# The order of TensorE's work within a step of a two-layer LSTM loop

### Which function is being tuned?

```python
def step(carry, x_t):
    new_carry = []
    x = x_t
    for l, (w_ih, w_hh, bias) in enumerate(layer_params):
        h, c = carry[l]
        gates = x @ w_ih.T + h @ w_hh.T + bias
        i_g, f_g, g_g, o_g = jnp.split(gates, 4, axis=-1)
        i_g = jnp.exp(i_g)
        f_g = jnp.exp(f_g)
        g_g = jnp.tanh(g_g)
        o_g = jax.nn.sigmoid(o_g)
        c = f_g * c + i_g * g_g
        h = o_g * jnp.tanh(c)
        new_carry.append((h, c))
        x = h
    return (tuple(new_carry), x)
...
proj_out = jax.nn.gelu(lstm_out @ proj_w.T + proj_b, approximate=False)
x = proj_out + input_seq
```

### Which lines change?

ScalarE's list gets layer 0's activations ahead of the copy of layer 1's state. On TensorE `layer1` is split in an input part and a recurrent part. A step was: layer 0's recurrent part, layer 1's turn, layer 1's input and recurrent parts, extras, layer 0's turn, the next input product of layer 0. It becomes: layer 0's recurrent part, layer 1's input part, layer 1's turn, the next input product of layer 0, layer 1's recurrent part, extras, layer 0's turn. The number of products and turns is the same.

```diff
--- before.py
+++ after.py
@@ -856,11 +856,11 @@
             keep_state0(0)
             weight_magnitudes(2)
             for t in range(1, T):
+                lstm_act(0, t + 1)
                 if t >= 2:
                     keep_state1(t - 2)
                 if t + 2 < WP:
                     weight_magnitudes(t + 2)
-                lstm_act(0, t + 1)
                 if t >= 5 and t % 2:
                     last_norm((t - 5) // 2)
                 lstm_tanh(0, t + 1)
@@ -1642,15 +1642,17 @@
                 e.wait_ge(hT_ready[0], t)
                 products(0, 1, h0T[:, (t - 1) % 2], False, True).then_inc(l_sum[0], 1)
 
-            def layer1(t):
+            def input_part1(t):
                 e.wait_ge(hT_ready[0], t + 1)
                 if t:
                     e.wait_ge(l_pre[1], t)
                     products(1, 2, h0T[:, t % 2], True, False)
-                    e.wait_ge(hT_ready[1], t)
-                    products(1, 3, step(yt, t - 1), False, True).then_inc(l_sum[1], 1)
                 else:
                     products(1, 2, h0T[:, 0], True, True).then_inc(l_sum[1], 1)
+
+            def recurrent1(t):
+                e.wait_ge(hT_ready[1], t)
+                products(1, 3, step(yt, t - 1), False, True).then_inc(l_sum[1], 1)
 
             def turn_state0(t):
                 e.wait_ge(l_h[0], t + 1)
@@ -1750,14 +1752,17 @@
             expert_groups(1, 13, 16)
             e.wait_ge(expert_used[1], GT * E // 2 - 1)
             for t in range(T):
-                if t == T // 2:
+                if t == T // 2 - 1:
                     e.wait_ge(xt3_ready, G)
                 if t:
                     recurrent0(t)
+                    input_part1(t - 1)
                 if t >= 2:
                     turn_state1(t - 2)
-                if t:
-                    layer1(t - 1)
+                if t + 1 < T:
+                    input_part(t + 1)
+                if t >= 2:
+                    recurrent1(t - 1)
                 if t == 1:
                     e.wait_ge(xn3_ready, TILES)
                     turn_group(1, xt3_turned)
@@ -1770,10 +1775,9 @@
                 if t >= 3 and t % 2:
                     projection((t - 3) // 2)
                 turn_state0(t)
-                if t + 1 < T:
-                    input_part(t + 1)
+            input_part1(T - 1)
             turn_state1(T - 2)
-            layer1(T - 1)
+            recurrent1(T - 1)
             gate_up(0, 0)
             turn_xq(5)
             gate_up(0, 1)
```

### Where does the old version spend its time?

One profiled execution on the slowest core, in us unless ns is written; L12 is line 12 of the kernel. 1 busy time (PEld: TensorE's weight loads), 2 busy tenths in 40 slices (PEclk: granted clock), 3 DMA queues, 4 the chain that ended last, 5 costly groups with the idle time before them and its releaser, 6 DMA issues.

```text
span 496.9 us, 5628 instructions
## 1 busy us (share of the span) xinstructions
PE 456.1 (92%) x1946; PEld 294.4 (59%) x1946; DVE 381.1 (77%) x692; ACT 184.5 (37%) x382; POOL 200.2 (40%) x196
## 2 busy tenths in 40 slices
PE   4899999999969999989896799999998999699997
PEld 3778888888854455768673323333323333488774
DVE  2479999879898896754695886788888876767882
ACT  1132433321632302235210145466465556434432
POOL 1355555538325131286711332323424512156541
PEclk9999999999999999789797989999999999799999
DMA  8999998842078000001000000000000000000000
GB/s 315 425 420 423 419 424 344 319 184 90 0 302 381 1 2 0 0 1 42 0 1 1 0 0 2 1 1 1 1 1 2 0 0 2 0 1 11 13 32 32
DMA packets 8139, 52.08 MB, mean 105 GB/s; under 512 B 936, under 2 KB 1968, under 8 KB 2992
## 3 DMA queue, kind: packets, MB, share of 16 engines
q1 hardware_dynamic: 8112, 51.74, 25.8%
HBM read 50.69 MB, written 1.05 MB: 104 GB/s over the span
## 4 chain that ended last, share of the span: by engine, by line
PE 41%; DVE 20%; ACT 4%; POOL 3%; issue 3%; DVEq 0%; ACTq 0%; POOLq 0%
PE ps L1426 11%; PE ps L1522 8%; PE ps L1626 8%; PE ps L1708 6%; PE ps L1741 4%; DVE pooled L1188 2%; DVE pooled L1186 2%; DVE attw L1181 2%; ACT pooled L728 1%; DVE hrow L1196 1%; DVE cst L1190 1%; DVE arena L1080 1%; DVE bst L946 1%; POOL rs L398 1%; POOL xn L479 1%
## 5 line engine op out<-in xcount | busy, mean ns | idle before, releaser
L1462 PE MATMUL ps<-arena 128*128 128x256 f32 x512 | 113.9, 384 | 9.3 <-DMA arena<-in_x 9.3
L1462 PEld LDWEIGHTS ps<-arena 128*128 128x128 f32 x512 | 98.0, 192 | 24.2 <-DMA arena<-in_x 10.8
L406 POOL TENSOR_TENSOR arena<-arena,pooled 128x2048 f32<-128x2048 f32 x16 | 58.9, 3682 | 64.5 <-DVE pooled L1013 64.5
L634 ACT ACTIVATE arena<-arena 128x2048 f32<-128x2048 f32 x16 | 30.6, 1911 | 84.1 <-POOL arena L406 84.1
L1626 PE MATMUL ps<-arena,h0T 128*64 128x512 f32 x248 | 59.3, 600 | 0.6 <-ACT h0T L733 0.6
L1008 DVE TENSOR_REDUCE pooled<-arena 128x128 f32<-128x2048 f32 x16 | 36.4, 2276 | 19.1 <-DMA arena<-in_xg 19.1
L1522 PE MATMUL ps<-high,x_high_low 128*128 128x512 f32 x128 | 41.5, 437 | 1.8 <-ACT x_high_low L684 1.0
L1426 PE MATMUL ps<-xtp,arena 128*128 128x512 f32 x96 | 41.8, 593 | 0.8 <-ACT xtp L612 0.8
L397 POOL TENSOR_SCALAR rs<-mv 128x1 f32<-128x1 f32 (+2 forms) x25 | 6.9, 278 | 86.8 <-DVE mv L950 86.8
L1011 DVE TENSOR_REDUCE pooled<-arena 128x128 f32<-128x2048 f32 x16 | 36.4, 2275 | 4.1 <-PE ps L1426 4.1
L1626 PE MATMUL ps<-arena 128*64 128x512 f32 x128 | 34.3, 660 | 3.9 <-issue 3.9
(11 more groups left out here) (170 smaller groups left out, 757.0 us busy)
## 6 DMA issues: line engine op xcount, KB each, us to landing
arena<-in_xg SPq DMA_DIRECT2D x16, 1024.0 KB, 15.7
arena<-in_x SPq DMA_DIRECT2D x15, 1024.0 KB, 13.8
arena<-in_lstm_w SPq DMA_DIRECT2D x1, 4096.0 KB, 22.8
arena<-in_convw SPq DMA_DIRECT2D x3, 1024.0 KB, 16.9
arena<-in_experts SPq DMA_DIRECT2D x1, 2048.0 KB, 9.3
arena<-in_w_gu SPq DMA_DIRECT2D x1, 1408.0 KB, 11.5
params<-in_params SPq DMA_DIRECT2D x1, 1038.0 KB, 26.1
arena<-in_convw SPq DMA_DIRECT2D x2, 512.0 KB, 6.0
```

Source lines behind the costliest of these rows:

```text
L406: pool.tensor_tensor(xg[n % XG], xg[n % XG], bc(mean[:, c % 2, cc * CR + r0:cc * CR + r0 + P].unsqueeze(2), [P, P, BS]), ALU.subtract).the ...
L634: e.activation(xg[n % XG], xg[n % XG], ACT.Square).then_inc(sq_ready, 1)
L1462: ins = e.matmul(ps[:, 2 * (c % 2) + o, 0:CR], convw[:, k, cc, o * P:(o + 1) * P], xin[:, k // 4, k % 4, cc], start=(k == 0 and cc == 0), ...
```

### How long did it take before?

| | before |
|---|---|
| median of 3 runs | 498.23 us |
| profiled execution, its own time | 498.66 us |
| its span | 496.9 us |
| mean granted TensorE clock | 0.966 |
| TensorE matmul busy | 456.1 us (92%) |
| VectorE busy | 381.1 us (77%) |
| ScalarE busy | 184.5 us (37%) |
| GpSimd busy | 200.2 us (40%) |
| loop, 359.50 to 378.00 us: TensorE, VectorE, ScalarE busy | 17.43, 14.80, 11.50 us |
| loop, 378.00 to 397.00 us: TensorE, VectorE, ScalarE busy | 16.76, 16.42, 10.43 us |

### Faster or slower?

Change in run time: +1.6%.

The changed kernel took 505.62 us (median of 4 runs, 504.94 to 507.32) where the kernel before took 497.38 us (median of 4, 495.50 to 499.24): a ratio of 1.0159, with a 95% interval of 1.0119 to 1.0200. It is slower by about 8.2 us.

A forecast was written before the change was run, and what follows sets the result against it. No engine is full; an uncovered handover and four products bound odd steps, VectorE the even ones. 6.5 us for odd steps and 2 for first ones, less some 0.5, give 498.2 + 8 = 506 us, range 500 to 511.

The forecast's parts named there:

- TensorE's gap: TensorE ahead of layer 0's recurrent product: idle until layer 1's gate addition, activations and the state copy are over, 1.75 us.
- The ring of an odd step: Handover latency and four products, 1.75 + 2 x 3.58, plus 0.3 for layer 1's turn and 0.1 for a signal: 9.3 us.
- The even steps: Even steps of the loop: stay at 10.26 us, as their limit on VectorE isn't touched.
- The odd steps' term: Odd steps of the loop: from 8.03 to 9.3 us, +1.3 us some five times, 6.5 us.
- The remaining terms: First steps, near 8.6 us: 0.7 us about three times, 2 us; less 0.5 where ScalarE's weight work delays a step.
- What the change gives: On TensorE: an end of waits of 0.3 to 0.8 us for layer 0's new state, within the 9.3 us.
- The way to 493 us: Layer 0's chain limits most steps; about 0.5 us saved in each of 14 shortens the loop; faster by over 0.5%: 0.08.

### Why was the prediction right?

The main cause of the slowdown is that layer 0's next input product no longer stands between layer 0's turn and its recurrent product, where it covered a handover that takes 1.75 us from layer 1's gate addition. Moved alone, in the kernel before, it brought 505.9 us where that kernel took 497.7; the whole change took 505.6. The forecast was 506 us.

**TensorE's gap.** The prediction had the copy of layer 0's state wait in ScalarE's list for layer 1's activations, and the next product start 1.75 us behind layer 1's gate addition, with nothing to cover it. The trace after shows 1.74 us (353.50 to 355.24), and TensorE's waits for this copy rose from 0.6 us in 2 times to 12.3 us in 15. With layer 0's turn moved ahead of the extras the time stayed (506.9 us), and with the copy then put ahead of layer 1's activations it fell to 500.5 us. Right, and by this cause.

**The ring of an odd step** (the chain from layer 1's gate addition in an even step to the next one), 1.75 us and four products, a turn and a signal, 9.3 us: measured 9.28 us (353.50 to 362.78). Its products took 7.26 us instead of the 7.16 of the forecast, and the signal, for which 0.1 us was put in, 0.02. Side work hardly changes it: it took 9.28 us with turns of rows and of weights in the gap, and 9.29 (373.06 to 382.35) with turns of rows alone.

**The even steps** were to stay at 10.26 us, because VectorE's list sets them there: measured 10.28 us (343.22 to 353.50). The chain of waits through that step is VectorE's own instructions, with ScalarE's activations and two operations of GpSimd (1.3 us) between them, and no product.

**The odd steps' term**, some five times 1.3 us, 6.5 us: with step k counted from the copy of layer 0's state k - 1 to that of state k (the first state is 0), steps 3, 5, 7, 9 and 11 together went from 40.67 to 47.28 us, 6.6 us.

**The remaining terms** were sized worse. The forecast added 2 us for about three first steps of near 8.6 us and took 0.5 us off. Steps 1 to 4 took 11.10, 8.92, 8.26 and 9.60 us before, and step 3 is already one of the five odd ones. The ten steps beside those five together gave 0.4 us (99.49 to 99.88). Steps 1 and 2 changed by 0.2 us in sum. Step 1 took 9.24 us instead of 11.10, since the early input product let VectorE add layer 0's second gates 2.9 us behind the first copy (279.57) instead of 4.8 (282.14). Step 2 took 11.00 us instead of 8.92, and here the clock has a part that the prediction didn't have: behind a wait of 2.17 us for the copy, its first two products took 5.35 us at a granted clock of 0.68. With layer 0's turn moved ahead of the extras they took 3.65, and the step 9.30. The even steps 4 to 12 lost 0.9 us of their length and steps 13 to 15 gained 1.0, step 14 alone 0.99 (9.02 to 10.01).

So the loop in the trace grew by 7.0 us against the 8 forecast; the medians differ by 8.2 us, and the interval of the ratio spans 5.9 to 9.9 us, so that this difference isn't resolved. That 506 and 505.6 us lie so near each other is in part luck: of the 2 us for the first steps, steps 1 and 2 gave 0.2.

**What the change gives**, an end to waits of 0.3 to 0.8 us for layer 0's new state, lies within the ring: the waits of its turn fell from 5.0 to 0.3 us and the time rose. Four of the five waits of before were of that size (0.46 to 0.77 us), the fifth, in step 1, was of 2.62. The way to 493 us, by which layer 0's chain limits most steps, didn't happen. Not forecast was a new wait of the early input product for VectorE to free its bank, 4.1 us in 5 times. It falls in even steps, from 6 to 14, and of these all but step 14 got no longer.

**The other two parts.** The prediction didn't say what they do alone. ScalarE's new order alone: 497.3 us, no difference, though TensorE's waits for the copy of layer 1's state rose from 0.9 to 4.9 us. Layer 1's input part ahead of its turn does no harm where the moved input product stands behind the turn: with that product put back the kernel took 501.8 us, and TensorE waited 8.7 us, 15 times, for the copy of layer 1's state, and 0.4 us, once, in the changed kernel. The costs of the parts don't add up: the new order leaves one product to cover two handovers.

### What carries over to other kernels?

Between the turn of a recurrent state and the product that reads it there is a handover over another engine, here the copy on ScalarE, which can itself wait for a third (VectorE's gate addition); find what the tensor engine runs meanwhile, and before moving that work count what is left to cover it. The length of the handover is set by the list of the engine that copies: here a copy of 0.26 us waited for three activations of another layer, which waited for a product placed just ahead. When parts of a reorder are tried, try them alone and together: layer 1's early input part cost 4.4 us without the moved input product and nothing measurable beside it, and that product alone cost 8.

### What did the runs show of the hardware?

A single wait of 3 us in a full loop was followed by a lower TensorE clock. In step 12 of the kernel that is the changed one with layer 0's next input product put back behind layer 0's turn, TensorE waited 3.02 us for layer 1's copy (timeline), and the product behind it took 3.18 us instead of 1.89. By stretches (core 0: us, busy us and instructions of PE, PEld, DVE, ACT, POOL, granted clock, DMA share, GB/s):

```profile
386.39 3.18 PE L1626 MATMUL ps<-arena,pooled 128*64 128x512 f32 x8 [3.02 <-ACT pooled L739]
```

```profile
383.00:386.40 3.40, 0.38 (x5) 0.15 (x3) 2.54 (x7) 2.58 (x7) 1.30 (x2) 1.00 0.00 0
386.40:389.60 3.20, 3.20 (x9) 0.70 (x10) 1.44 (x7) 0.31 (x1) 0.89 (x2) 0.59 0.00 0
389.60:393.00 3.40, 3.40 (x17) 1.81 (x19) 2.93 (x9) 2.27 (x8) 0.00 (x0) 0.89 0.00 0
```

The granted clock was 0.59 in the stretch of that product, so the lower level of 1.2 GHz for most of it, and 1.00 ahead of it, while the engine was nearly idle. The changed kernel waited 2.01 us in the same step and kept 1.00. Step 12 took 13.20 us with the product put back, 13.23 and 13.62 in the two kernels with layer 0's turn ahead of the extras (granted clock 0.87 over that step in all three), and 11.40 in the changed one. The length of the one wait doesn't decide alone: the kernel before with ScalarE's new order waited 2.40 us in that step and kept 1.00, while with the turn ahead of the extras a wait of 2.16 us was followed by products of 2.43 and 3.14 us instead of 1.94 and 1.89. That the clock depends on how busy the array has lately been is what the Trainium skill says too (TensorE: Matmul & The Clock Gate, "What's actually happening"); these rows agree.

The wait itself begins on VectorE. One of its multiplications took 2.99 us instead of 0.29, and ended when an operation of GpSimd did; in the changed kernel it came later into that operation and took 1.82 us. With VectorE late, layer 0's gates were added at 384.63, and ScalarE's new order has the copy of layer 1's state behind the activations of these gates: its turn had ended at 383.37, and the copy began at 386.08. In the kernel before, where the order was the other and the same multiplication also took 2.99 us, the two waits of layer 1 in this step were of 0.73 and 0.86 us. The timelines, with the product put back and then of the changed kernel:

```profile
377.21 3.19 POOL L487 TENSOR_TENSOR gu_parts<-arena,gu_parts 128x1408 fp32r<-128x1408 f32 x1
...
377.56 2.99 DVE L1186 TENSOR_TENSOR pooled<-attw,cst 128x128 f32<-128x128 f32 x1 [0.48 <-ACT attw L722]
```

```profile
382.02 3.17 POOL L487 TENSOR_TENSOR gu_parts<-arena,gu_parts 128x1408 fp32r<-128x1408 f32 x1
...
383.52 1.82 DVE L1186 TENSOR_TENSOR pooled<-attw,cst 128x128 f32<-128x128 f32 x1 [0.48 <-ACT attw L722]
```

VectorE's ended at 380.55 and 385.34 us, each 0.15 us behind GpSimd's (380.40 and 385.19). The Trainium skill (SBUF — State Buffer, "SBUF: two separate sides") has the two engines share a pair of ports, held by one of them for a whole instruction, also between a VectorE operation with two inputs in SBUF and a GpSimd operation that reads SBUF. Both traces agree with it, as the two VectorE operations here have two such inputs; that it is the ports that hold them isn't shown by a run.
